# A relational graph layer: edge lists without padding, summed by (pair, tile) entries read from tables

**Profile.** One profiled execution on the slowest core, in us unless ns is written; L12 is line 12 of the kernel. 1 busy time (PEld: TensorE's weight loads), 2 busy tenths in 40 slices (PEclk: granted clock), 3 DMA queues, 4 the chain that ended last, 5 costly groups with the idle time before them and its releaser, 6 DMA issues.

```text
span 2826.7 us, 56172 instructions
## 1 busy us (share of the span) xinstructions
PE 2280.1 (81%) x10466; PEld 1003.3 (35%) x10467; DVE 1918.6 (68%) x5937; ACT 1331.5 (47%) x3423; POOL 1439.5 (51%) x1488
## 2 busy tenths in 40 slices
PE   2699998999898999889989998887776666676177
PEld 1344444444444444444444444443221111111043
DVE  8686446799677777777767777888775444544731
ACT  4567776677555555555555555555540000000232
POOL 0100000000676766666666665777777777777244
PEclk9999999999999999999999999999996676655579
DMA  8322222222787877797777786777779777777754
GB/s 284 115 93 90 89 89 78 78 89 79 236 249 242 248 240 249 236 231 242 234 219 239 237 215 171 207 206 221 207 207 220 227 224 229 221 204 194 214 172 146
DMA packets 225829, 542.07 MB, mean 192 GB/s; under 512 B 31813, under 2 KB 64581, under 8 KB 225730
## 3 DMA queue, kind: packets, MB, share of 16 engines
q0 software_dynamic: 118592, 387.95, 48.0%
q1 hardware_dynamic: 107138, 153.09, 15.6%
HBM read 441.41 MB, written 101.71 MB: 192 GB/s over the span
## 4 chain that ended last, share of the span: by engine, by line
PE 37%; DVE 17%; issue 14%; DMA 12%; POOL 9%; DVEq 8%; ACT 3%; ACTq 0%; POOLq 0%; SPq 0%
DMA gath<-table,gidx 10%; PE bank L656 8%; POOL gath L377 8%; PE bank L682 6%; PE bank L644 5%; PE bank L646 5%; PE bank L645 5%; PE bank L684 5%; DVEq L1034 4%; DVE ohc L1020 3%; DVE ohr L1019 3%; DVE oh L1028 2%; DVE work L891 2%; DMA gath<-ffn_rows,fgi 1%; ACT trow L476 1%
## 5 line engine op out<-in xcount | busy, mean ns | idle before, releaser
L377 POOL DMA_INDIRECT gath<-table,gidx x1404 | 1350.9, 962 | 1187.9 <-DVE gidx L1089 656.6
L682 PE MATMUL bank<-gath,oh 128*128 128x512 f16 x1404 | 598.3, 426 | 331.7 <-DMA gath<-table,gidx 204.1
L1038 DVE SCALAR_TENSOR_TENSOR acc<-bank,ex,acc 128x512 f32 x702 | 526.8, 750 | 452.5 <-PE bank L684 357.0
L684 PE MATMUL bank<-gath,oh 128*128 128x512 f16 x1404 | 604.8, 431 | 0.0
L644 PE MATMUL bank<-big 128*128 128x512 f16 x1360 | 520.2, 382 | 8.5 <-ACT bank L464 7.8
L645 PE MATMUL bank<-big 128*128 128x512 f16 x1360 | 519.3, 382 | 0.0
L646 PE MATMUL bank<-big 128*128 128x512 f16 x1360 | 519.2, 382 | 0.0
L656 PE MATMUL bank<-ohc,ohr 128*128 128x388 f16 (+3 forms) x2544 | 439.0, 317 | 32.4 <-ACT ohr L488 32.2
L476 ACT ACTIVATE trow<-bank 128x512 f16<-128x512 f32 x320 | 189.9, 593 | 507.7 <-PE bank L646 507.7
L682 PEld LDWEIGHTS bank<-gath,oh 128*128 128x128 f16 x1404 | 139.8, 100 | 785.9 <-issue 320.4
L1020 DVE TENSOR_SCALAR ohc<-iota_h,big 128x388 f16<-128x388 f16 (+3 forms) x1272 | 416.6, 329 | 0.0
(11 more groups left out here) (181 smaller groups left out, 1368.0 us busy)
## 6 DMA issues: line engine op xcount, KB each, us to landing
table<-trow SPq DMA_DIRECT2D x320, 256.0 KB, 2.2
gath<-table,gidx POOLq DMA_INDIRECT x1404, 3.8
big<-in_L_gnn_W_rel SPq DMA_DIRECT2D x16, 1024.0 KB, 5.4
wstage<-in_L_gnn_W_rel SPq DMA_DIRECT2D x60, 256.0 KB, 3.7
big<-in_L_ffn_W SPq DMA_DIRECT2D x8, 1024.0 KB, 5.6
ffn_rows<-acc SPq DMA_DIRECT2D x20, 256.0 KB, 2.1
ffn_rows<-trow SPq DMA_DIRECT2D x20, 256.0 KB, 2.0
gath<-in_x SPq DMA_DIRECT2D x19, 256.0 KB, 2.9
```

Of the source, the lines that this page charges most:

```text
L377: pool.indirect_dma_start(out=gath[:, v * 2 * D:(v + 1) * 2 * D], out_offset=None, in_=table[d].ap(), in_offset=bass.IndirectOffsetOnAxis( ...
L682: nc.tensor.matmul(ps, oh[:, v, :], gath[:, v * 2 * D:v * 2 * D + D], start=(v % GT == 0), stop=False)
L684: nc.tensor.matmul(ps, oh[:, v, :], gath[:, v * 2 * D + D:(v + 1) * 2 * D], start=False, stop=(v % GT == GT - 1)).then_inc(agg, 1)
L1038: V.scalar_tensor_tensor(out=tile, in0=ag[v // GT % 3][:, :], scalar=agg_scale, in1=tile, op0=ALU.mult, op1=ALU.add).then_inc(agg_read, 1)
```

**Timings so far.**

- time, median of 3 runs (lowest to highest): 2829.02 us (2825.18 to 2831.26)
- time of the profiled execution: 2828.62 us
- its span: 2826.7 us
- busy: PE, VectorE, ScalarE, POOL: 2280.1, 1918.6, 1331.5, 1439.5 us
- gathers of table rows: 1404, 256 KB each
- granted TensorE clock, 190 to 1950 us, as a share of full speed: 0.99
- granted TensorE clock, 2080 to 2560 us: 0.68

**Task.**

```python
x0 = layernorm(x)
h_self = x0 @ W_self.T + b_self
H_all = einsum('rod,nd->rno', W_rel, x0) + b_rel[:, None, :]      # 16 projections of all nodes
agg = segment_sum(H_all[rel, dst], src, 2500) + segment_sum(H_all[rel + 8, src], dst, 2500)
x1 = x + relu(h_self + agg)
y = layernorm(x1)
bin = sum(y[:, 0:1] > BINS, axis=-1)                              # 8 bins
out = x1 + y @ W_ffn[bin]                                         # one matrix per bin
```

**Change tried.**

- A direction's 625 columns of edges (and one of padding) are sorted in 4 blocks of 156 or 158 columns, and no tile's list is padded any more. A direction has 313 pairs of lists, hence 626 gathers instead of 702.
- A pair can hold edges of several target tiles. The work is now a list of entries, one for each meeting of a pair with a target tile: PAIRS + 19 in a block, 389 in a direction, 778 in all. Tables made on the chip say for each entry which target tile, which ring slot and which pair it needs. PE and VectorE read them into registers at every entry. An entry takes 4 matmuls (2 lists x high and low half).
- The two code products of a column become one: the one-hot matrix of the target row is stationary, and the one-hot matrix of the column, multiplied by the high and the low code side by side, is the moving operand (312 columns).
- VectorE makes the one-hot matrices of 4 columns by one instruction each, and both of an entry's by one.
- SyncE now waits for gathered pairs and passes them to PE by one counter (`arrived`); when a pair's last entry is summed it gives its slots back to POOL (`freed`). The stores of the table rows and the weight loads move from SyncE to ScalarE's queue.
- Loops over tiles are written out, with a fixed place (slot) for each piece of sorting.

The core of the diff (the tables are made by `meetings` and `write_tables` on VectorE from counts that PE adds up):

```diff
-BLOCKS = [[(0, 350, 388), (350, 275, 314)], [(0, 300, 338), (300, 325, 364)]]
+COLS = ((0, 156), (156, 156), (312, 156), (468, 158))
+PAIRS = [n // 2 for _, n in COLS]
+ENTRIES = [q + NT - 1 for q in PAIRS]
+PD, ED = sum(PAIRS), sum(ENTRIES)
+RING = 9
+HOTS = 6
+CG = 4
...
+GROUP_SLOTS = [(46, 80), (160, 32), (196, 32), (232, 32), (272, 40), (324, 48), (390, 60), (470, 60)]
+TABLE_SLOTS = [154, 188, 222, 258, 306, 366, 444, 524]
+LIST_SLOTS = [157, 193, 229, 265, 314, 374, 452, 532]
+COUNT_SLOTS = (0, 88)
+RANK_SLOTS = (23, 44, 111)
...
+            def take_pair(i):
+                sp.wait_ge(got[i % RING], 32 * (i // RING + 1))
+                sp.sem_inc(arrived, 1)
+            def give_back(blk, i):
+                d, k = divmod(blk, NB)
+                sp.wait_ge(lists, blk + 1)
+                sp.nop(nofuse=True)
+                last = sp.value_load(last_at[32 * k:32 * k + 1, i:i + 1], min_val=1, max_val=2 * ED)
+                sp.wait_ge(agg, last)
+                sp.sem_inc(freed, 1)
+            for blk in range(2 * NB):
+                for i in range(PAIRS[blk % NB]):
+                    take_pair(pair_base(blk) + i)
+                    if i >= 2:
+                        give_back(blk, i - 2)
+                    elif blk:
+                        give_back(blk - 1, PAIRS[(blk - 1) % NB] - 2 + i)
...
+            def gather_pair(i, d):
+                if i >= RING:
+                    pool.wait_ge(freed, i - RING + 1)
+                for t in range(2 * i, 2 * i + 2):
+                    v = t % (2 * RING)
                     pool.indirect_dma_start(
                         out=gath[:, v * 2 * D:(v + 1) * 2 * D], out_offset=None, in_=table[d].ap(),
+                        in_offset=bass.IndirectOffsetOnAxis(ap=gidx[:, t:t + 1], axis=0)).then_inc(got[i % RING], 16)
+            pool.wait_ge(gath_free, 1)
+            for blk in range(2 * NB):
+                d, k = divmod(blk, NB)
+                pool.wait_ge(lists, blk + 1)
+                if k == 0:
+                    for u in range(4):
+                        pool.wait_ge(row_out[u], 16 * (1 + R * ITS * (d + 1)))
+                for i in range(PAIRS[k]):
+                    gather_pair(pair_base(blk) + i, d)
...
+            def store_rows(t):
+                u = t % STEPS
+                d, row = divmod(t * P, VROWS)
+                act.wait_ge(proj_read, t + 3)
+                act.dma_start(table[d].ap()[row:row + P, :], trow[:, u, :]).then_inc(row_out[u], 16)
+            def multiply_codes(blk, i):
+                d, (f, n) = blk // NB, group_columns(blk, i)
+                g, wide = group_base(blk) + i, COLS[blk % NB][1]
+                act.wait_ge(hot_ready, g + 1)
+                for v in range(n):
+                    for h, code in enumerate((e_hi[d], e_lo[d])):
+                        last = nc.scalar.activation(mov[:, g % 2, v, h * wide:(h + 1) * wide], ohc[:, g % 2, v, 0:wide],
+                                                    ACT.Copy, scale=code[:, f + v:f + v + 1])
+                last.then_inc(code_ready, 1)
...
-            def permute(n, u, perm):
-                cols, win = perm[4:6]
-                pe.wait_ge(code_ready, perm_step(perm, n, u) + 1)
-                for v in range(cols[u]):
-                    s = (u % 2) * 5 + v
                     for h in range(2):
-                        mm = nc.tensor.matmul(pm[h][:, 0:win], ohr[:, s, h, :], ohc[:, s, 0:win], start=False,
-                                              stop=False, skip_group_check=True)
...
+            def permute(blk, i):
+                n, (c0, wide) = group_columns(blk, i)[1], COLS[blk % NB]
+                g = group_base(blk) + i
+                if i == 0 and blk:
+                    pe.wait_ge(lists, blk)
+                pe.wait_ge(code_ready, g + 1)
+                for v in range(n):
+                    mm = nc.tensor.matmul(pm[:, 0:2 * wide], ohr[:, g % 2, v, :], mov[:, g % 2, v, 0:2 * wide],
+                                          start=(i == 0 and v == 0), stop=(CG * i + v == wide - 1),
+                                          skip_group_check=True)
+                mm.then_inc(code_used, 1)
+            def sum_entry(e):
+                pe.wait_ge(oh_ready, e + 1)
+                pe.wait_ge(agg_read, e + 1)
+                pe.nop(nofuse=True)
+                blk = entry_block(e)
+                at = row_at[32 * (blk % NB):32 * (blk % NB) + 1, e - entry_base(blk), 0:2]
+                _, (rows_at, pairs) = nc.values_load_multi_w_load_instructions(
+                    at, engines=[mybir.EngineType.PE], min_val=0, max_val=(RING - 1) * 4 * D)
+                pe.wait_ge(arrived, pairs)
+                ps = ag[e % 3][:, :]
+                for v in range(2):
                     for h in range(2):
+                        mm = nc.tensor.matmul(ps, oh[:, e % HOTS, v * P:(v + 1) * P],
+                                              gath[:, bass.ds(rows_at + (2 * v + h) * D, D)],
+                                              start=(v == 0 and h == 0), stop=(v == 1 and h == 1))
+                mm.then_inc(agg, 1)
...
-            def sum_tiles(i, vs):
-                for v in vs:
-                    t = LT * i + v
-                    ps = ag[v // GT % 3][:, :]
-                    if v % GT == 0:
-                        pe.wait_ge(oh_ready, t + GT)
-                        pe.wait_ge(agg_read, LT // GT * i + v // GT + 1)
-                    pe.wait_ge(got[v], 16 * (i + 1))
-                    nc.tensor.matmul(ps, oh[:, v, :], gath[:, v * 2 * D:v * 2 * D + D], start=(v % GT == 0),
-                                     stop=False)
-                    nc.tensor.matmul(ps, oh[:, v, :], gath[:, v * 2 * D + D:(v + 1) * 2 * D], start=False,
-                                     stop=(v % GT == GT - 1)).then_inc(agg, 1)
...
-            def hot_codes(n, u, perm):
-                d, cols, win = perm[0], *perm[4:6]
-                back = 2 if len(cols) == 4 else (1, 3, 2)[u]
-                dve.wait_ge(code_used, perm_step(perm, n, u) - back + 3)
-                for v in range(cols[u]):
-                    s = (u % 2) * 5 + v
-                    f = perm_column(perm, n, u, v)
-                    V.tensor_scalar(ohr[:, s, 0, :], iota_h[:, 0:P], e_row[d][:, bass.ds(f, 1)], None, ALU.is_equal)
-                    last = V.tensor_scalar(ohc[:, s, 0:win], iota_h[:, 0:win], e_col[d][:, bass.ds(f, 1)], None,
-                                           ALU.is_equal)
-                last.then_inc(hot_ready, 1)
-            def one_hots(i, vs):
-                for v in vs:
-                    t = LT * i + v
-                    dve.wait_ge(agg, t + 1)
-                    V.tensor_scalar(oh[:, v, :], iota_h[:, 0:P], loc[:, bass.ds(t, 1)], None,
-                                    ALU.is_equal).then_inc(oh_ready, 1)
-            def accumulate(i, vs):
-                for v in vs[::GT]:
-                    g = LT // GT * i + v // GT
-                    j = dve.value_load(lbin[0:1, bass.ds(g, 1)], min_val=0, max_val=NT - 1)
-                    tile = acc[:, bass.ds(j * D, D)]
-                    dve.wait_ge(agg, LT * i + v + GT + LT)
-                    dve.wait_ge(agg_read, g + 3)
-                    V.scalar_tensor_tensor(out=tile, in0=ag[v // GT % 3][:, :], scalar=agg_scale, in1=tile,
-                                           op0=ALU.mult, op1=ALU.add).then_inc(agg_read, 1)
...
+            def hot_codes(blk, i):
+                d, (f, n) = blk // NB, group_columns(blk, i)
+                g, wide = group_base(blk) + i, COLS[blk % NB][1]
+                dve.wait_ge(code_used, g + 1)
+                V.tensor_tensor(by_twos(ohr[:, g % 2, 0:n, :].rearrange("p n c -> p (n c)"), n),
+                                iota_h[:, 0:P].rearrange("p (n a s) -> p n a s", n=1, s=2).broadcast_to([P, n, P // 2, 2]),
+                                paired(e_row[d][:, 2 * f:2 * (f + n)], n, P), ALU.is_equal)
+                V.tensor_tensor(ohc[:, g % 2, 0:n, 0:wide].rearrange("p n (a s) -> p n a s", s=2),
+                                iota_h[:, 0:wide].rearrange("p (n a s) -> p n a s", n=1, s=2).broadcast_to(
+                                    [P, n, wide // 2, 2]),
+                                paired(e_col[d][:, 2 * f:2 * (f + n)], n, wide), ALU.is_equal).then_inc(hot_ready, 1)
+            def list_hots(e):
+                blk = entry_block(e)
+                if e >= HOTS:
+                    dve.wait_ge(agg, e - HOTS + 1)
+                dve.nop(nofuse=True)
+                at = hot_at[32 * (blk % NB):32 * (blk % NB) + 1, e - entry_base(blk), 0:2]
+                _, (tile, place) = nc.values_load_multi_w_load_instructions(
+                    at, engines=[mybir.EngineType.DVE], min_val=0, max_val=8 * PD - 4)
+                V.tensor_tensor(by_twos(oh[:, e % HOTS, :], 2),
+                                iota_n[:, bass.ds(tile, P)].rearrange("p (n a s) -> p n a s", n=1, s=2).broadcast_to(
```

(188 more changed lines are left out.)

706 lines of the change are left out of this document (294 added, 412 removed).

**Forecast.** The prediction took PE as full until gathers begin and the gathers' data as the limit after the table stores. From 2829 us it subtracted 100 (projection), 60 (last stretch) and 15 (setup): about 2655 us, range 2530 to 2790.

**After the run.** The kernel now needs 13.2% more time.

The changed kernel takes 3201.11 us (median of 4 runs, 3193.9 to 3207.12) where the kernel before took 2827.1 us beside it: a ratio of 1.132, 95% interval 1.1292 to 1.1348. It is 13% slower, far outside the range given.

A forecast was written before the change was run, and what follows sets the result against it.

The forecast's parts named there:

- ScalarE's longer turns: Between the first gathers and the last table store: with register reads, expected to consume the 45 us saved by columns.
- more accumulates: After the table stores: 389 accumulates of 0.75 us per direction instead of 351, within a 40 us deduction from the gathers' gain.
- SyncE's hand-over: After the table stores: SyncE passing on pairs and slots, counted with accumulates and table lookups in one 40 us deduction.
- 85 us: Costs set against gains: 45 us for reads and ScalarE turns before the last table store, 40 us after it.
- The first stretch: Table stores from 108.5 us until gathers begin near 715 us: PE full, fewer code products beside the projection, about 100 us less.
- the setup: Work before the table stores begin at 108.5 us: 15 us gained.
- The second stretch: From about 715 to 1714 us, PE projects direction 1 and sums direction 0: 45 us less by columns, expected to be consumed.
- The third stretch: About 900 us after 1714 us, summing direction 1: 626 gathers for 702 save 98 us, less 40 us of costs.
- The strongest way to the other side: Table reads before each of 778 entries stall PE and VectorE half a microsecond: about 2900 us; chance of slower 0.12.
- the 175 us: Whole kernel: the expected gain, from terms of 100, 60 and 15 us.

**Why the prediction was wrong.**

The main cause of the loss: every entry now reads its places from tables in registers, on PE and on VectorE, in the instruction streams that also issue their work. The forecast put these reads, together with ScalarE's longer turns, more accumulates and SyncE's hand-over, at 85 us; the reads with their arithmetic cost 619. With PE and VectorE taking the same places from constants, and nothing else changed, the kernel took 2581.7 us where the changed kernel took 3201.1 and the kernel before 2827.1: the rest of the change is worth 245 us, and the reads take 619. That comparison takes out each read with its address arithmetic and checks of bounds together; how much of it is the read alone was not measured apart.

**The first stretch: right, but part of the gain is work moved on.** The forecast said about 100 us less for the projection with fewer code products beside it, and 15 from the setup, for which it named no row. The first gather starts at 594 us instead of 711, and of these 117 us 14 come before the first table row (94.2 instead of 108.5 us). By the count of code products in the traces, 160 columns of edges are sorted here instead of 350, and 622 and 470 in the two later stretches instead of 575 and 347.

**The second stretch: the mis-sized term.** The forecast counted columns, found 45 us less, and wrote "which I expect register reads on PE and VectorE and longer ScalarE turns to consume": reads and turns together were worth 45 us to it. The stretch grew from 1003 to 1306 us. Each of its 389 entries puts 0.88 us of reads into PE's stream and 1.47 us into VectorE's, where the kernel before had one VectorE read of 0.305 us with its arithmetic in each of 351 sums. The entry's matmuls last 1.03 us together and VectorE's two instructions on it 1.04 us: the reads are about as long as the work. With constants on both engines the stretch is 861 us long, 445 us less, and 142 us less than before the change: without the reads it would have gained more than the 45 us. The lost time has two parts that add up. PE's idle time fell from 298 to 11 us, which is 287. Its busy time fell from 1008 to 849 us for the same matmuls; 113 of these 159 us are the entries' own (475 to 361). Almost without gaps PE was granted the full clock, 1.00 (2.4 GHz), and with them 0.89, part of it at 1.2 GHz. By these clocks 849 us would become about 954 (849 / 0.89, an estimate); what the other 54 us are was not traced. The Trainium skill, page "TensorE: Matmul & The Clock Gate", section "A second HAM failure mode: psum-queue depth-cycling", tells of a kernel whose PE idles briefly but often between groups of matmuls and so swings between the two levels; the trace agrees, with a granted clock of 0.89 beside 298 us of idle time and 1.00 beside 11.

**The third stretch: a limit that was carried over.** The forecast took the gathers' pace, 1.29 us each, as the limit after the change too, and multiplied it by 626 instead of 702, which is 98 us less, and took back 40 us of that for entries, tables and hand-over. The stretch grew from 903 to 1082 us, and POOL waited 322 us for free slots. Once the code products have ended, one entry takes 2.30 us on average (148 accumulates in 340 us), and VectorE's stream sets that: with constants on PE alone it stays at 2.31 us (160 in 370 us), with constants on VectorE alone it falls to 2.02 (129 in 260 us). With code products, between 2150 and 2500 us, 108 accumulates take 350 us, 3.24 us each.

Even without the reads of both engines the stretch takes 923 us, 21 more than before the change, so the 98 us of fewer gathers did not come even then. Where no code products run, the gathers have their old pace again (268 in 346 us, 1.29 us each); where they run, 358 gathers take 577 us, 1.61 us each. The kernel before kept 1.29 us beside its code products too (311 in 401 us). The forecast had no term for code products in this stretch, though the change leaves 470 columns to sort in it instead of 347, and PE waits 170 us for ScalarE's copies of the codes, eight in a row between two entries. How much is due to the further columns and how much to the longer turns is open: no run changed either alone.

**The strongest way to the other side was the one that happened.** The forecast named it as "table reads before every entry stall PE and VectorE", at half a microsecond in each of 778 entries, with a time of 2900 us, and gave slower a chance of 0.12. Its sum is too low by its own terms: 778 x 0.5 = 389 us on 2655 make 3044 us, or 2959 if the 85 us above are part of them. Measured it is 619 us / 778 = 0.80 us an entry. The forecast named no row for the half microsecond. The trace of the kernel before has such a read in VectorE's stream, 0.305 us for one value. At that price three values in 778 entries take 712 us of that stream (an estimate without their arithmetic, and as if none of it were hidden), more than the 175 us that the forecast expected to gain.

**The hand-over by SyncE**, which the forecast counted among the costs of the third stretch, costs nothing that was measured once the reads are gone: with PE waiting for the gathers' own counters and POOL for the sums, beside constants, the kernel took 2580.0 us, against 2581.7 with the hand-over.

**Which of the two engines.** Constants on PE alone gave 250 us back (2951.0 us), constants on VectorE alone 395 us (2805.9 us, 0.9% below the kernel before), and both together 619. The single gains add up to 645, so each engine's reads have a cost of their own. With all reads kept, but ahead of the waits that stood before them, 124 us came back (3076.8 us): that much of the cost is that a read starts only when the waits before it have ended. Whether one read of all three values on VectorE would give more back was not tried.

**What to carry to other kernels.**

Saved padding is paid for by places that are known only at run time: before a loop over fixed places becomes a loop over table entries, count the register reads of one entry on each engine, with their arithmetic, and compare the sum with the work of that entry, as one stream issues both (here 1.47 us of reads beside 1.04 us of work on VectorE). Place such a read ahead of the waits, and expect the next engine's reads to take the wait over. When work is spread anew over a kernel, give it a term in every stretch that it lands in. "issue" in the waits of an engine whose stream holds a read can also be a wait for another engine that stood before the read, so change each engine alone before you name the culprit.

**What the runs showed of the hardware that was not expected.**

SyncE's register read in the changed kernel (count, duration min/median/max in ns):

```profile
L350 SPq TENSOR_LOAD <-last_at x624: 260/267/938, 606.2 to 3000.4; - x156
```

A register read of one value from on-chip memory took 0.316 us in VectorE's stream, 0.267 us in SyncE's, and of two values by one instruction 0.533 us on VectorE and 0.537 us on PE: on VectorE a second value in the same read costs about 0.22 us, and 0.17 to 0.21 us of arithmetic and checks come on top for each. The Trainium skill, page "Runtime: NRT & Kernel Launch", section "Instruction fetch mechanics", gives some 200 ns a register for the loads of registers that the runtime adds to a program, even in bulk. The reads here are from on-chip memory: the second value's 0.22 us is near that figure, the first one's 0.27 to 0.32 us lies above it.

The equality of 128 x 256 one-hot values by a two-input instruction took 0.28 to 0.29 us where two single ones of 128 x 128 had taken 0.27 us each. VectorE's compute time fell from 1918.6 to 1702.8 us in all, while its stream became the limit: busy time did not show it.
